# Row maxima of attention on two half arrays at once, with scores and side work in one ring of three banks

## The chip, the core and the metric

The kernel runs on one core of a Trainium2 chip. Its five engines work side by side, each through its own list of instructions: TensorE (PE; its weight loads are PEld) multiplies matrices, VectorE (DVE) and ScalarE (ACT) work element by element, GpSimd (POOL) does the same more slowly and issues indirect transfers, SyncE (SP) issues the other transfers. They meet through semaphores alone. TensorE writes its products to PSUM, memory in banks of 128 x 512 float32. The metric is the device time of one execution in microseconds, the median of several.

## What is computed

A macaron block: half a mixture of experts, attention, and half the same mixture again, over x of 4 x 1024 x 128 in float32.

```python
x = x + 0.5 * ffn(layernorm(x))          # 8 experts, the best 2 for each row
x = x + attention(layernorm(x))
x = x + 0.5 * ffn(layernorm(x))          # the same weights

def attention(x):                        # 16 heads of 8 features
    qkv = (x @ W_qkv.T).reshape(b, n, H, DH).transpose(0, 2, 1, 3)
    score = softmax(einsum('bhif,bhjf->bhij', qkv, qkv) / SQRT_D, axis=-1)
    attn = einsum('bhij,bhjf->bihf', score, qkv)
    return attn.reshape(b, n, F) @ W_o.T
```

Queries, keys and values are the same array. The softmax takes the maximum of each row of scores away before it takes exponentials, so every score is needed once for its row's maximum and once for its exponential.

## The kernel before, in words

The program has three parts: the first mixture of experts (to about 400 us), the attention, and the second mixture (from about 1420 us). The change touches the attention.

**Products in three parts.** A float32 feature is split into three bfloat16 parts (`PARTS`). A head's 8 features become 72 rows (`ROWS`) of an operand: each part of the one side against each of the other. One product of 72 rows so gives scores in float32 precision. The operands of a team of 4 heads lie in `left` and `right`, three sets in turn (`OPERANDS`), and are loaded through DRAM (`sync_prepare` writes the parts and their copies, `sync_operands` loads six pieces a team). Rows 72 to 95 are blank. In rows 96 to 98 `right` holds the row maxima, negated and in three parts, against ones in `left`, so that the second product of the scores comes out with the maximum already taken off.

**Units, slots, blocks.** A slot is one score product: 128 keys against 512 queries (half of the 1024) of one head, 99 rows, into `bank[0]` or `bank[1]` in turn (`tensor_scores`, L1483). ScalarE turns it into exponentials, `probs` (L887). Four slots, one for each head of a team, are a unit. Value products of a unit (`tensor_values`, L1498) follow in the second slot of the next unit: the exponentials against values of 8 features and a column of ones (for the sum), four heads at once on column tiles of 32, summed in `bank[3]` over the 8 units of a half. Two halves are a team: 64 slots, 16 units, called a block here. There are 4 batches of 4 teams: 16 blocks, 1024 slots.

**Maxima.** Ahead of the scores run the maximum products (`tensor_row_max`, L1467): 128 queries against 512 keys, on the full array, twice for all 1024 keys, into one of two pairs of banks (`wide`). VectorE reduces 128 x 1024 to one negated maximum a row (L1225). There are 512 such reductions, two a unit in the long run. A table (`max_upto`) sets how many products follow each slot: 35 before the first slot, two after each slot until a lead of some 81 is reached, then 1, 0, 1, 2.

**Side work.** Everything else is a chore, planned at a slot in the table `chores`, and each engine runs its steps of a chore after its own work of that slot. A *place* brings the maxima of a team into the operands: TensorE transposes them (L1513), ScalarE copies them out of PSUM (L937), VectorE splits them into three parts (`vector_place`, L1293 and L1296), SyncE sends them to DRAM and back into `right`. A *finish* ends a half: ScalarE copies `bank[3]` (L910), TensorE transposes it (L1519), VectorE divides by the sums (L1240, L1242). *Rows* multiplies a finished half batch with W_o (L1525, L1532) and VectorE adds it to x (L1249). *Prepare* makes the next batch's operands, *route* begins the second mixture for a batch that is done, both partly on GpSimd. All of it shares one bank, `bank[2]` (`SideBank`): a filling waits until the one before is emptied. Before the first team VectorE blanks `right` and ScalarE `left`.

Of the kernel before, what the change touches and what calls it, by code (L numbers as in the profile page):

```python
# [23 lines left out]
class SideBank:  # L24
# [3 lines left out]
    def __init__(self, psum, filled, by_act, by_dve):  # L28
        self.psum, self.filled = psum, filled
        self.by = {"act": by_act, "dve": by_dve}  # L30
        self.place, self.emptied, self.last = {}, {}, None
        self.counts = {"act": 0, "dve": 0}
        self.before = {}

    def plan(self, name, emptier):
        assert name not in self.place, name
        self.place[name] = len(self.place) + 1
        self.before[name] = self.last
        self.counts[emptier] += 1
        self.last = self.emptied[name] = (self.by[emptier], self.counts[emptier])  # L40

    def full(self, name):
        return self.filled, self.place[name]

    def empty_before(self, name):
        return self.before[name]


def build_macaron(nc, x, w_qkv, w_o, ln_g, ln_b, router_w, eg, eb, w1, b1, w2, b2, wo, bo, out):
# [31 lines left out]

    PARTS = 3
    ROWS = DH * PARTS * PARTS
    MROWS = -(-ROWS // 32) * 32
    KROWS = MROWS + PARTS
    TEAM = 4
    TEAMS = HEADS // TEAM
# [15 lines left out]
    with stack:  # L103
# [116 lines left out]
        neg_max = sbuf("att_neg_max", [P, 2, 2, TEAM, HT], owner=minding)  # L220
        max_rest = sbuf("att_max_rest", [TEAM * BT, P], owner=minding)
        max_parts = sbuf("att_max_parts", [TEAM * BT, 2, PARTS, P], BF16, minding)
# [11 lines left out]
        q_dram = nc.dram_tensor("q_parts_dram", [B, P, PARTS, N], BF16)  # L234
        q_copies_dram = nc.dram_tensor("q_copies_dram", [B, PARTS, P, PARTS, N], BF16)
# [40 lines left out]
        blank_dve = semaphore("blank_by_dve")  # L276
        blank_act = semaphore("blank_by_act")
# [4 lines left out]
        operands_in = [semaphore(f"operands_in{s}") for s in range(OPERANDS)]  # L282
        max_out = semaphore("max_parts_out")
        max_in = [semaphore(f"max_in{s}") for s in range(OPERANDS)]
        maxed = semaphore("row_max_scores")
        reduced = semaphore("row_max_reduced")
        max_split = semaphore("max_split")
        scored = semaphore("scores")
        exp_done = semaphore("exp_done")
# [4 lines left out]
        route_bank = [SideBank(bank[b], semaphore(f"route_full{b}"), semaphore(f"route_emptied{b}"), None)  # L294
                      for b in range(B)]
        att_bank = SideBank(bank[2], semaphore("side_full"), semaphore("side_by_act"), semaphore("side_by_dve"))
# [58 lines left out]
        def route_fillings(job):  # L355
            yield 3, ("turn", 0)
            if job[3] > 4:
                yield 4, ("turn", 4)
            yield 5, ("logits",)
            yield 9, ("tally",)  # L360

        for job in JOBS[:B]:
            for _, name in route_fillings(job):
                route_bank[job[1]].plan((job, *name), "act")


        LEAD = 4
        PLACE_LAG = 2
# [8 lines left out]
        def max_steps(slot):  # L377
            return range(max_upto[slot - 1] if slot else MAX_FIRST, min(max_upto[slot], MAX_STEPS))

        def max_of(step):  # L380

            n, keys = divmod(step, 2)
            i, n = divmod(n, TEAM * BT)
            g, n = divmod(n, TEAM * HT)
            j, t = divmod(n, HT)
            return i, g, j, t, keys


        PLACINGS = [(0, 0, 1), (0, 1, 1)] + [(i, 0, 2) for i in range(1, NTEAM)]

        def placing_ready(n):
            i, g, many = PLACINGS[n]
            return i * TEAM * BT + (g + many) * TEAM * HT
# [7 lines left out]

        for n in range(len(PLACINGS)):
            due = 2 * placing_ready(n) + PLACE_LAG
            slot = next((s for s in range(NSCORES) if max_upto[s] >= due), NSCORES)
            if MAX_FIRST >= due:
                first_chores.extend(("place", n, k) for k in range(4))
            else:
                for k in range(4):
                    plan(slot + k, "place", n, k)
        for i in range(NTEAM):  # L410
            b, team = divmod(i, TEAMS)
            for half in range(2):
                at = i * TURN + (half + 1) * BT * UNIT + 1
                for k, wait in enumerate((1, 5, 7)):
                    plan(at + wait, "finish", (i, half), k)
                if team == TEAMS - 1:
                    for k, wait in enumerate((9, 10, 13, 15)):
                        plan(at + wait, "rows", (b, half), k)
            if team == 0 and b + 1 < B:
                plan(i * TURN + 2, "mix", b + 1, 0)  # L420
                for k, wait in enumerate((21, 23, 26, 46, 48, 50, 52, 54, 56, 58, 60, 62, 88, 90, 92, 94, 96)):
                    plan(i * TURN + wait, "prepare", b + 1, k)
            if team == 0 and b:
                for k in range(ROUTE_STEPS):
                    plan(i * TURN + 98 + (0, 4, 7, 29, 31, 33, 37, 41, 59, 62, 66, 70, 80)[k], "route", JOBS[B + b - 1], k)
# [6 lines left out]
        def fillings(what, which, step):  # L432

            if what == "place" and step == 0:
                yield (what, which), "act"
            elif what == "finish" and step == 1:
# [1164 lines left out]
```

## Time and profile before

| | |
|---|---|
| median of 3 runs | 1672.79 us (1672.79 to 1684.79) |
| profiled execution, its own time | 1673.26 us |
| span of its trace | 1671.5 us |
| PE busy | 1354.1 us (81%) |
| DVE busy | 1200.1 us (72%) |
| ACT busy | 897.3 us (54%) |
| POOL busy | 434.1 us (26%) |
| mean granted TensorE clock | 0.931 of 2.4 GHz |

The page's busy times are of the whole span. Ends of matmuls are modelled and several are in flight at once, so the distance of their starts says more than their length. The clock column of a stretch is the share of 2.4 GHz that was granted on average; the two levels are 1.2 and 2.4 GHz.

### The profile page before, as it was taken

How to read it: one execution, taken by the hardware profiler on the slowest of the kernel's cores; microseconds unless marked ns; L12 is line 12 of the kernel's file. 1: busy time of each engine (PE TensorE's matmuls, PEld its weight loads, DVE VectorE, ACT ScalarE, POOL GpSimd, SP SyncE). 2: the span in 40 equal slices, each digit the busy share in tenths (PEclk: the TensorE clock that was granted, in tenths of full speed). 3: DMA queues.
4: the chain of work that ended last, by engine and by line, in shares of the span. 5: the costliest groups of instructions: out<-in, count | busy, mean ns of one | idle time of the engine just before them, and what ended most of it. 6: DMA issues, size and time to landing. Idle time of an engine off the chain costs nothing.

```text
span 1671.5 us, 21837 instructions
## 1 busy us (share of the span) xinstructions
PE 1354.1 (81%) x6942; PEld 691.0 (41%) x6942; DVE 1200.1 (72%) x2231; ACT 897.3 (54%) x1790; POOL 434.1 (26%) x424
## 2 busy tenths in 40 slices
PE   3620999994568999999899999899998861999993
PEld 2620888883112322233222233223222120888882
DVE  7840788885678788777887778887888043788885
ACT  1100555553234777667666777576776640555552
POOL 2473233332011200012540113320033322233331
PEclk9999999996579999999999999899999875999997
DMA  6012544541610411004110141011100002555544
GB/s 215 23 52 94 197 179 181 197 177 32 155 32 1 131 31 30 18 14 130 30 39 18 30 105 31 10 46 31 30 2 2 26 14 80 189 185 193 184 178 154
DMA packets 69506, 144.73 MB, mean 87 GB/s; under 512 B 12618, under 2 KB 36014, under 8 KB 69104
## 3 DMA queue, kind: packets, MB, share of 16 engines
q1 hardware_dynamic: 60304, 126.39, 23.9%
q0 software_dynamic: 9088, 16.94, 3.1%
q8 instruction: 57, 0.93, 0.2%
q14 instruction: 57, 0.47, 0.1%
HBM read 49.14 MB, written 36.35 MB: 51 GB/s over the span
## 4 chain that ended last, share of the span: by engine, by line
PE 66%; DVE 17%; POOL 5%; issue 5%; ACT 3%; DMA 3%; SPq 2%; ACTq 0%; POOLq 0%; DVEq 0%
PE bank L1498 13%; PE bank L1483 13%; PE wide L1467 10%; DVE att_neg_max L1225 8%; PE bank L1405 6%; PE bank L1407 6%; PE bank L1416 4%; POOL rows_dram L721 4%; PE wide L1416 4%; PE wide L1405 2%; PE wide L1407 2%; ACT att_probs L887 2%; DVE stats L976 1%; PE wide L1367 1%; PE bank L1519 1%
## 5 line engine op out<-in xcount | busy, mean ns | idle before, releaser
L887 ACT ACTIVATE att_probs<-bank 128x512 f32<-128x512 f32 x1024 | 574.6, 598 | 291.0 <-PE bank L1483 284.7
L1225 DVE TENSOR_REDUCE att_neg_max<-wide 128x1 f32<-128x1024 f32 x512 | 602.6, 1219 | 159.7 <-PE wide L1467 159.2
L1483 PE MATMUL bank<-att_right,att_left 99*128 99x512 bf16 x1024 | 399.5, 393 | 25.4 <-ACT att_probs L887 17.4
L1467 PE MATMUL wide<-att_right,att_left 96*128 96x512 bf16 x1024 | 366.2, 398 | 55.3 <-DVE att_neg_max L1225 37.8
L1498 PE MATMUL bank<-att_probs,att_values 128*16 128x512 f32 x2048 | 280.3, 620 | 0.8 <-ACT att_probs L887 0.8
L1483 PEld LDWEIGHTS bank<-att_right,att_left 99*128 99x128 bf16 x1024 | 98.8, 98 | 410.7 <-ACT att_probs L887 341.3
L845 ACT ACTIVATE ffn_silu<-ffn_x2c,ffn_rec 128x256 f32<-128x256 f32 x312 | 158.4, 508 | 159.6 <-DVE ffn_x2c L1150 159.6
L730 POOL DMA_INDIRECT y_dram<-ffn_y,ffn_block_rows x156 | 152.9, 980 | 347.1 <-ACT ffn_y L862 318.8
L1150 DVE TENSOR_SCALAR ffn_x2c<-bank,ffn_rec 128x256 f32<-128x256 f32 x234 | 125.9, 538 | 116.2 <-PE bank L1407 116.2
L1467 PEld LDWEIGHTS wide<-att_right,att_left 96*128 96x128 bf16 x1024 | 100.7, 100 | 166.8 <-DVE att_neg_max L1225 84.0
L721 POOL DMA_INDIRECT rows_dram<-rows,place_i x128 | 124.4, 972 | 130.0 <-DVE rows L1083 92.9
L1405 PE MATMUL bank<-ffn_block_t,ffn_rec 128*128 128x256 f32 x468 | 142.3, 386 | 1.1 <-ACT ffn_block_t L813 1.1
L1407 PE MATMUL bank<-ffn_block_t,ffn_rec 128*128 128x256 f32 x468 | 141.5, 384 | 0.0
L1160 DVE SCALAR_TENSOR_TENSOR ffn_hidden<-bank,ffn_rec,ffn_silu 128x256 f32<-128x256 f32 x234 | 111.5, 477 | 14.4 <-ACT ffn_silu L845 14.4
L696 POOL TENSOR_TENSOR rstd<-shifted,minus_half 128x8 f32<-128x8 f32 (+1 forms) x18 | 27.8, 1547 | 316.0 <-DVE shifted L999 240.0
L1367 PE MATMUL wide<-identity,ffn_block_rows 128*128 128x128 f32 x156 | 31.0, 281 | 96.0 <-DMA ffn_block_rows<-rows_dram 94.5
L1407 PEld LDWEIGHTS bank<-ffn_block_t,ffn_rec 128*128 128x128 f32 x468 | 90.5, 193 | 12.8
L1405 PEld LDWEIGHTS bank<-ffn_block_t,ffn_rec 128*128 128x128 f32 x468 | 84.3, 194 | 10.1 <-ACT ffn_block_t L813 1.9
L813 ACT COPY ffn_block_t<-wide 128x256 f32<-128x256 f32 x78 | 27.5, 353 | 94.8 <-PE wide L1367 94.8
L1416 PE MATMUL bank<-ffn_hidden,ffn_rec 128*128 128x256 f32 x312 | 75.1, 384 | 2.1 <-DVE ffn_hidden L1167 2.1
L741 POOL TENSOR_TENSOR rstd<-shifted,minus_half 128x8 f32<-128x8 f32 x4 | 6.6, 1659 | 265.1 <-DVE shifted L1265 265.1
L1416 PE MATMUL wide<-ffn_hidden,ffn_rec 128*128 128x256 f32 x312 | 74.0, 380 | 1.8 <-DVE ffn_hidden L1167 1.8
(182 smaller groups left out, 1317.7 us busy)
## 6 DMA issues: line engine op xcount, KB each, us to landing
ffn_rec<-record SPq DMA_DIRECT2D x78, 776.5 KB
ffn_block_rows<-rows_dram SPq DMA_DIRECT2D x78, 130.0 KB
att_left<-q_parts_dram SPq DMA_DIRECT2D x48, 192.0 KB
att_right<-q_copies_dram SPq DMA_DIRECT2D x48, 192.0 KB
q_copies_dram<-att_parts SPq DMA_DIRECT2D x12, 576.0 KB, 7.8
record<-in_L_ffn_W SPq DMA_DIRECT2D x16, 256.0 KB, 6.8
last_y<-y_dram SPq DMA_DIRECT2D x8, 512.0 KB, 7.9
y_dram<-ffn_y,ffn_block_rows POOLq DMA_INDIRECT x156
```

The lines of the kernel that those rows point to most:

```text
L721: G.indirect_dma_start(rows_dram[k_ffn][:, :], bass.IndirectOffsetOnAxis(ap=r.place_i[:, k, t:t + 1], axis=0), r.rows[:, t, k, :], None).t ...
L730: G.indirect_dma_start(y_dram[k][:, :], bass.IndirectOffsetOnAxis(ap=block_rows[:, i % SLOTS, r, GOES:GOES + 1].bitcast(I32), axis=0), y[: ...
L845: S.activation(silu[:, n % 2, :], x2c[:, n % 2, :], ACT.Silu, bias=rec[:, i % SLOTS, BIAS2 + c:BIAS2 + c + 1]).then_inc(silu_done, 1)
L887: S.activation(probs[:, slot % PROBS, :], bank[slot % 2][:, :], ACT.Exp, scale=SCALE).then_inc(exp_done, 1)
L1150: V.tensor_scalar(x2c[:, n % 2, :], chunk_bank[n % 4][:, 0:BLOCK], rec[:, s, CLIP_LO + c:CLIP_LO + c + 1], rec[:, s, CLIP_HI + c:CLIP_HI + ...
L1225: V.tensor_reduce(out=neg_max[:, i % 2, g, j, t:t + 1], in_=wide[n % 2][:, :], axis=AX.X, op=ALU.max, negate=True).then_inc(reduced, 1)
L1405: TE.matmul(both[:, 0:BLOCK], rec[:, s, W2 + c * P:W2 + (c + 1) * P], block_t[:, m % 2, :], start=True, stop=True)
L1407: TE.matmul(both[:, BLOCK:2 * BLOCK], rec[:, s, W1 + c * P:W1 + (c + 1) * P], block_t[:, m % 2, :], start=True, stop=True).then_inc(chunke ...
L1416: last = TE.matmul(y_bank[n % 2], rec[:, s, WO + c * F:WO + (c + 1) * F], hidden[:, n % 2, c, :], start=(c == 0), stop=(c == HC - 1))
L1467: score = TE.matmul(wide[n % 2][:, keys * HALF:(keys + 1) * HALF], left[0:MROWS, s, j, at:at + P], right[0:MROWS, s, j, keys * HALF:(keys ...
L1483: TE.matmul(bank[slot % 2][:, :], left[0:KROWS, s, j, kt * P:(kt + 1) * P], right[0:KROWS, s, j, half * HALF:(half + 1) * HALF], start=Tru ...
L1498: last = TE.matmul(bank[3][j * VS:j * VS + VW, :], values[:, b % 2, kt, team * TEAM + j, :], probs[:, (UNIT * n + j) % PROBS, :], start=(k ...
```

## The change

A team's four heads are now laid out as two pairs. The operands of the first two heads keep rows 0 to 71. Those of the last two are moved to rows 56 to 127, with the rows below them blank, so that 64 of their rows fill the upper half of the partitions. A head's maximum takes the 64 rows that fit (the product of the third parts is left out of it). One unit of maxima is now two products of 64 rows each, one head on rows 0 to 63 and the other on rows 64 to 127, for 128 queries and one half of the keys, into the two banks of a `wide` pair. VectorE reduces both to 128 x 2, and after 16 of them takes the smaller of the two key halves (L1293 of the changed kernel). A place now serves one half: 32 of them in place of 17.

The two banks of the scores and the side bank become one ring of three, `Banks`. Every filling, score or side work, takes the next bank in the planned order, and waits for the emptying of the filling three before it. The split of the maxima moves from VectorE to GpSimd, except the first part, which ScalarE now casts itself. Blanking moves to GpSimd. 26 reductions come before the first slot, then one follows each second slot until all are done. The operands are loaded in 19 pieces a team in place of 6, straight from the parts, without the copies. The number of rows in the scores is 75 for the first pair and 128 for the second.

```diff
-class SideBank:
+class Banks:
...
     def empty_before(self, name):
-        return self.before[name]
+
+        at = self.place[name] - len(self.banks)
+        return self.emptied[self.order[at]] if at >= 0 else None
...
-    MROWS = -(-ROWS // 32) * 32
-    KROWS = MROWS + PARTS
+    MAIN = ROWS - DH
+    KLOW = ROWS + PARTS
+    HIGH = P - MAIN
+    LEAST_AT = HIGH - DH
+    MAX_AT = (ROWS, LEAST_AT - PARTS)
...
-        att_bank = SideBank(bank[2], semaphore("side_full"), semaphore("side_by_act"), semaphore("side_by_dve"))
+        att_bank = Banks(bank[0:3], semaphore("bank_full"), semaphore("emptied_by_act"), semaphore("emptied_by_dve"))
...
-        MAX_STEPS = 2 * NTEAM * TEAM * BT
-        MAX_FIRST = TEAM * BT + PLACE_LAG + 1
+        HALF_UNITS = PAIR * HT * 2
+        MAX_UNITS = 2 * NTEAM * HALF_UNITS
+        PLACE_LAG = 10
+        MAX_FIRST = HALF_UNITS + PLACE_LAG
         max_upto, done = [], MAX_FIRST
-        STEPS_AFTER = [1, 0, 1, 2]
         for slot in range(NSCORES):
-            done += 2 if done < TURN + 1 + LEAD * UNIT + slot - slot % UNIT else STEPS_AFTER[slot % UNIT]
-            max_upto.append(done)
+            done += slot % 2
+            max_upto.append(min(done, MAX_UNITS))
...
+        first_chores.extend(("place", 0, k) for k in range(4))
+        for n in range(1, PLACINGS):
+            slot = next(s for s in range(NSCORES) if max_upto[s] >= min((n + 1) * HALF_UNITS + 2, MAX_UNITS))
+            for k in range(4):
+                plan(slot + k, "place", n, k)
...
-                for k, wait in enumerate((1, 5, 7)):
+                for k, wait in enumerate((1, 5, 6)):
                     plan(at + wait, "finish", (i, half), k)
...
+        def pool_blank(s):
+            if s < 2:
+                pool_settle(G.memset(values[:, s, :, :, :], 0.0))
+                G.memset(values[:, s, :, :, DH:DH + 1], 1.0).then_inc(values_blanked, 1)
+            G.memset(left[0:HIGH, s, PAIR:TEAM, :], 0.0)
+            G.memset(right[0:HIGH, s, PAIR:TEAM, :], 0.0).then_inc(blanked, 1)
+
+        def pool_place(n):
+            mine, rest = max_parts[:, n % 2, :, :], max_rest[:, :]
+            G.wait_ge(max_taken, n + 1)
+            G.wait_ge(*att_bank.emptied["place", n])
+            for k in range(1, PARTS):
+                pool_settle(G.tensor_tensor(rest, rest, mine[:, k - 1, :], ALU.subtract))
+                last = G.tensor_copy(mine[:, k, :], rest)
+                if k < PARTS - 1:
+                    pool_settle(last)
+            last.then_inc(max_split, 1)
...
-            S.copy(max_rest[0:many, :], att_bank.psum[0:many, 0:P]).then_inc(att_bank.by["act"], 1)
+            maxima = att_bank.bank(("place", n))[0:TEAM * HT, 0:P]
+            S.copy(max_rest[:, :], maxima).then_inc(max_taken, 1)
+            S.copy(max_parts[:, n % 2, 0, :], maxima).then_inc(att_bank.by["act"], 1)
...
+            V.tensor_reduce(out=neg_part[:, h % 2, keys, p::PAIR, t],
+                            in_=wide[n % 2][:, :].rearrange("p (k n) -> p k n", k=PAIR), axis=AX.X, op=ALU.max,
                             negate=True).then_inc(reduced, 1)
+            if n % HALF_UNITS == HALF_UNITS - 1:
+                V.wait_ge(reduced, n + 1)
...
+            for k, (rows, j) in enumerate(((slice(0, MAIN), p), (slice(HIGH, P), PAIR + p))):
+                score = TE.matmul(wide[n % 2][:, k * HALF:(k + 1) * HALF], left[rows, s, j, at:at + P],
+                                  right[rows, s, j, keys * HALF:(keys + 1) * HALF], start=True, stop=True)
+            score.then_inc(maxed, 1)
...
-            if slot >= 2:
-                TE.wait_ge(exp_done, slot - 1)
+            if att_bank.empty_before(("score", slot)):
+                TE.wait_ge(*att_bank.empty_before(("score", slot)))
+            rows = slice(0, KLOW if j < PAIR else P)
```

How the order moves shows best around a finish. On TensorE before, at the third finish (L1483 score, L1467 maximum product, L1498 value products, L1519 the finish's transposes; the names in brackets are the semaphores that an instruction waits for):

```order
L1498 MATMUL bank3<-att_probs,att_values 16x512 [waits exp_done,value_copied,side_by_act]
L1498 MATMUL bank3<-att_probs,att_values 16x512 x3
L1483 MATMUL bank0<-att_right,att_left 128x512 [waits exp_done]
L1467 MATMUL wide1<-att_right,att_left 128x512 [waits row_max_reduced]
L1519 MATMUL bank2<-identity,att_o_t 128x128 [waits value_copied,side_by_act]
L1519 MATMUL bank2<-identity,att_o_t 128x128 x3
L1483 MATMUL bank1<-att_right,att_left 128x512 [waits exp_done]
L1467 MATMUL wide1<-att_right,att_left 128x512
L1467 MATMUL wide0<-att_right,att_left 128x512 [waits row_max_reduced]
L1483 MATMUL bank0<-att_right,att_left 128x512 [waits exp_done]
L1467 MATMUL wide0<-att_right,att_left 128x512
L1483 MATMUL bank1<-att_right,att_left 128x512 [waits exp_done]
```

The same place now (L1540 score, L1524 the two products of a pair, L1556 value products, L1576 the finish's transposes):

```order
L1556 MATMUL bank3<-att_probs,att_values 16x512 x3
L1540 MATMUL bank0<-att_right,att_left 128x512 [waits emptied_by_act]
L1576 MATMUL bank1<-identity,att_o_t 128x128 [waits value_copied,emptied_by_act]
L1576 MATMUL bank1<-identity,att_o_t 128x128 x3
L1540 MATMUL bank2<-att_right,att_left 128x512 [waits emptied_by_act]
L1524 MATMUL wide1<-att_right,att_left 128x512 [waits row_max_reduced]
L1524 MATMUL wide1<-att_right,att_left 128x512
L1540 MATMUL bank0<-att_right,att_left 128x512 [waits emptied_by_act]
L1540 MATMUL bank1<-att_right,att_left 128x512 [waits emptied_by_dve]
L1524 MATMUL wide0<-att_right,att_left 128x512 [waits row_max_reduced]
L1524 MATMUL wide0<-att_right,att_left 128x512
L1556 MATMUL bank3<-att_probs,att_values 16x512 [waits emptied_by_act]
```

Before, scores alternated between two banks and waited for ScalarE alone, and the transposes had a bank of their own. Now the transposes take a bank of the ring, and the third filling after them, a score, waits for VectorE.

VectorE at that finish now (L1286 reduction of a pair, L1307 and L1309 the finish, L1293 the smaller of the two key halves):

```order
L1286 TENSOR_REDUCE att_neg_part<-wide0 128x2 [waits row_max_scores]
L1286 TENSOR_REDUCE att_neg_part<-wide1 128x2 [waits row_max_scores]
L1307 RECIPROCAL att_inv_sum<-bank1 128x16 [waits bank_full]
L1309 TENSOR_TENSOR att_attn<-bank1,att_inv_sum 128x4x32 [waits dve_own]
L1286 TENSOR_REDUCE att_neg_part<-wide0 128x2 [waits row_max_scores]
L1286 TENSOR_REDUCE att_neg_part<-wide1 128x2 [waits row_max_scores]
L1293 TENSOR_TENSOR att_neg_max<-att_neg_part 128x16 [waits bank_full,row_max_reduced]
```

VectorE comes to the finish after the reduction of `wide1`, the pair that stands on TensorE between the transposes and the waiting score. The order of VectorE's finish after a reduction is as before.

## Rows read from the trace of the kernel before

**Rows 1.** Page, costliest groups: line, engine, operation, shapes, count | busy us, mean ns | idle before, releaser

```profile
L887 ACT ACTIVATE att_probs<-bank 128x512 f32<-128x512 f32 x1024 | 574.6, 598 | 291.0 <-PE bank L1483 284.7
L1225 DVE TENSOR_REDUCE att_neg_max<-wide 128x1 f32<-128x1024 f32 x512 | 602.6, 1219 | 159.7 <-PE wide L1467 159.2
...
L1498 PE MATMUL bank<-att_probs,att_values 128*16 128x512 f32 x2048 | 280.3, 620 | 0.8 <-ACT att_probs L887 0.8
```

**Rows 2.** Busy time by stretches of the attention: first block, undisturbed block, undisturbed stretch, end

```profile
core 0: us, PE busy (x) PEld busy (x) DVE busy (x) ACT busy (x) POOL busy (x), PEclk, DMA share, GB/s
470.50:555.10 84.60, 71.35 (x312) 19.18 (x312) 68.09 (x83) 39.89 (x71) 8.93 (x11) 0.89 0.07 15
604.60:653.40 48.80, 47.32 (x267) 13.23 (x265) 39.79 (x42) 36.23 (x68) 0.00 (x0) 1.00 0.12 26
1104.00:1130.00 26.00, 25.00 (x141) 7.28 (x139) 20.12 (x21) 18.99 (x36) 0.00 (x0) 1.00 0.00 1
1297.00:1363.00 66.00, 54.63 (x274) 12.47 (x274) 14.45 (x58) 44.69 (x85) 14.24 (x15) 0.89 0.05 16
```

**Rows 3.** Timeline of one undisturbed unit: start us, length us, engine, line, operation

```profile
922.05 0.39 PE L1483 MATMUL bank<-att_right,att_left 99*128 99x512 bf16 x1
...
922.37 1.05 PE L1498 MATMUL bank<-att_probs,att_values 128*16 128x512 f32 x8
...
923.35 0.39 PE L1483 MATMUL bank<-att_right,att_left 99*128 99x512 bf16 x1
...
923.58 0.38 PE L1467 MATMUL wide<-att_right,att_left 96*128 96x512 bf16 x1
...
923.78 2.17 ACT L887 ACTIVATE att_probs<-bank 128x512 f32<-128x512 f32 x4 [0.70 <-PE bank L1483]
923.80 0.38 PE L1483 MATMUL bank<-att_right,att_left 99*128 99x512 bf16 x1
...
924.43 2.35 DVE L1225 TENSOR_REDUCE att_neg_max<-wide 128x1 f32<-128x1024 f32 x2 [0.51 <-PE wide L1467]
...
925.24 1.05 PE L1498 MATMUL bank<-att_probs,att_values 128*16 128x512 f32 x8
```

**Rows 4.** Timeline around a finish: copy, transposes, next score, division

```profile
899.82 0.58 ACT L910 COPY att_o_t<-bank 128x512 f32<-128x512 f32 x1
...
902.71 0.60 PE L1519 MATMUL bank<-identity,att_o_t 128*128 128x128 f32 x4
...
903.15 0.38 PE L1483 MATMUL bank<-att_right,att_left 99*128 99x512 bf16 x1
...
906.06 0.25 DVE L1240 RECIPROCAL att_inv_sum<-bank 128x16 f32<-128x16 f32 x1
906.34 0.29 DVE L1242 TENSOR_TENSOR att_attn<-bank,att_inv_sum 128x128 f32<-128x128 f32 x1
```

**Rows 5.** Timeline around an addition and a place

```profile
913.87 0.68 DVE L1249 TENSOR_TENSOR x_sb<-x_sb,bank 128x512 f32<-128x512 f32 x1
...
914.61 0.28 PE L1513 MATMUL bank<-identity,att_neg_max 128*32 128x128 f32 x1 [2.39 <-DVE x_sb L1249]
...
914.73 0.38 PE L1483 MATMUL bank<-att_right,att_left 99*128 99x512 bf16 x1
```

**Rows 6.** Timeline of the beginning: first reductions, first place, first score

```profile
443.79 20.05 DVE L1225 TENSOR_REDUCE att_neg_max<-wide 128x1 f32<-128x1024 f32 x17 [9.01 <-PE wide L1467]
...
463.08 0.42 PE L1513 MATMUL bank<-identity,att_neg_max 128*16 128x128 f32 x1
...
470.57 0.61 PE L1483 MATMUL bank<-att_right,att_left 99*128 99x512 bf16 x1 [7.07 <-DMA att_right<-max_parts_dram]
```

**Rows 7.** Timeline of TensorE near the end, when no maxima are left

```profile
1305.88 1.05 PE L1498 MATMUL bank<-att_probs,att_values 128*16 128x512 f32 x8
...
1308.74 1.05 PE L1498 MATMUL bank<-att_probs,att_values 128*16 128x512 f32 x8
```

**Rows 8.** Timeline of GpSimd in a route chore

```profile
822.16 10.64 POOL L714 TENSOR_SCALAR rows<-xf,mean_var,rstd 128x256 f32<-128x256 f32 x8
```

More of the change, by code:

```diff
@@ L282, in build_macaron @@
         operands_in = [semaphore(f"operands_in{s}") for s in range(OPERANDS)]
+        ones_in = [semaphore(f"ones_in{s}") for s in range(OPERANDS)]
         max_out = semaphore("max_parts_out")
@@ new lines, in placed_before @@
+        def placed_before(n):
+            return sum(m // 2 % OPERANDS == n // 2 % OPERANDS for m in range(n))
+        def sync_place(n):
+            i, g = divmod(n, 2)
+            s = i % OPERANDS
+            Q.wait_ge(max_split, n + 1)
+            Q.dma_start(max_dram[i, g].rearrange("k j (t q) -> (j t) k q", q=P),
+                        max_parts[:, n % 2, :, :]).then_inc(max_out, 16)
+            Q.wait_ge(max_out, 16 * (n + 1))
+            if i < OPERANDS:
+                Q.wait_ge(blanked, i + 1)
+            for side in range(2):
+                heads = slice(side * PAIR, (side + 1) * PAIR)
+                Q.dma_start(right[MAX_AT[side]:MAX_AT[side] + PARTS, s, heads, g * HALF:(g + 1) * HALF],
+                            max_dram[i, g, :, heads, :]).then_inc(max_in[s], 16)
@@ L670, in pool_program @@
             pool_experts(0)
+            G.wait_ge(combined, HC * BLOCKS)
+            for r in range(YSETS):
+                G.wait_ge(scattered_y[r], y_scatters(BLOCKS, r))
+            pool_blank(0)
             for chore in PREPARED:
+                pool_chore(*chore)
+            pool_blank(1)
+            pool_blank(2)
+            for chore in first_chores:
                 pool_chore(*chore)
@@ L680, in pool_chore @@
                 pool_prepare(which, step)
+            elif what == "place" and step == 2:
+                pool_place(which)
             elif what == "mix":
@@ L795, in scalar_route @@
                 S.wait_ge(*side.full(name))
-                S.copy(r.xf_t[:, at * P:(at + 4) * P], side.psum[:, :]).then_inc(side.by["act"], 1)
+                S.copy(r.xf_t[:, at * P:(at + 4) * P], side.bank(name)[:, :]).then_inc(side.by["act"], 1)
             elif step == 5:
@@ L913, in scalar_chore @@
                 S.wait_ge(*att_bank.full(("rows", which, 0)))
-                S.copy(attn_t[:, half * HALF:(half + 1) * HALF], att_bank.psum[:, :]).then_inc(att_bank.by["act"], 1)
+                S.copy(attn_t[:, half * HALF:(half + 1) * HALF],
+                       att_bank.bank(("rows", which, 0))[:, :]).then_inc(att_bank.by["act"], 1)
             elif what == "prepare" and step in (4, 6, 8, 10):
@@ L1230, in vector_chore @@
                 vector_route(which, step)
-            elif what == "place" and step == 2:
-                vector_place(which)
             elif what == "finish" and step == 2:
@@ L1235, in vector_chore @@
                 b, team = divmod(i, TEAMS)
-                o = att_bank.psum[:, 0:HT * P].rearrange("p (t j d) -> p t j d", t=HT, j=TEAM)
+                o = att_bank.bank(("finish", which))[:, 0:HT * P].rearrange("p (t j d) -> p t j d", t=HT, j=TEAM)
                 V.wait_ge(*att_bank.full(("finish", which)))
@@ L1341, in tensor_route @@
                 for t in range(4):
-                    last = TE.transpose(side.psum[:, t * P:(t + 1) * P], r.xf[:, at + t, :], identity[:, :])
+                    last = TE.transpose(side.bank(name)[:, t * P:(t + 1) * P], r.xf[:, at + t, :], identity[:, :])
                 last.then_inc(side.filled, 1)
@@ L1502, in tensor_chore @@
         def tensor_chore(what, which, step):
-            for name, _ in fillings(what, which, step):
-                if what != "route" and att_bank.empty_before(name):
-                    TE.wait_ge(*att_bank.empty_before(name))
-            side = att_bank.psum
+            for fill, _, name, _ in fillings(what, which):
+                if what != "route" and fill == step:
+                    side = att_bank.bank(name)
+                    if att_bank.empty_before(name):
+                        TE.wait_ge(*att_bank.empty_before(name))
             if what == "route":
```

363 lines of the change are left out of this document (171 added, 192 removed).

## Prediction

> **What bounds the kernel now.** I read the page's table of costly groups first, for the durations and for what ended each engine's idle time [rows 1]. The reader is to see there that the reduction of row maxima, VectorE's largest work, idles 159.7 us and almost always for TensorE. Then the table of stretches [rows 2]: in an undisturbed one (1104 to 1130 us) TensorE is busy 25.00 of 26 us, VectorE 20.12, ScalarE 18.99. So TensorE sets the pace of the attention; its margin over VectorE is about a fifth. Then the timeline of one unit, which is four scores [rows 3]. From one group of value products to the next, 922.37 to 925.24, it takes 2.87 us. Starts of full-array products of 512 columns lie 0.22 apart (923.58 to 923.80). Score to value products takes 0.32 (922.05 to 922.37), so entering the 32-column tiles costs 0.10, and the value products hold TensorE 0.98 until the next score. ScalarE needs 2.17 for the four exponentials and VectorE 2.35 for the two reductions. A product's result is taken 0.43 after its start (score 923.35, exponential 923.78).
>
> The attention is 256 units, 16 blocks of 16. An undisturbed block takes 48.8 us [rows 2]: 16 x 2.87 = 45.9, and 2.9 for two finishes and a place. The first block takes 84.6, with VectorE busy 68.09 of it: there it makes up its lead over the scores at two reductions a unit more than later. Sums below go against the profiled run's own 1673.26 us, which is 0.5 over the median of 1672.79.
>
> **The pairs.** Each unit had four maximum products at 0.22 on TensorE; now it has two pairs on two half arrays. I take it that the halves of a pair run beside each other, since eight value products of 0.62 each already fit into 1.05 us on column tiles [rows 3]. What the trace lacks is a change between full array and row halves. Its bounds: 0.10, as into the column tiles [rows 3], and nothing, as from the narrow transpose of the maxima to a score, 0.12 for 128 columns that stream about 0.11 in the finish's transposes (0.44 for four) [rows 4, 5]. I take 0.10, because the value products are the only rows here in which several tiles work at once, which is what the pairs do. The Trainium skill, page TensorEngine Tiling (Array Packing), section Tiling Modes, speaks against this change: a change of tiling mode drains the engine. By that rule every change pays, as in the sum; without it the time would be that of the first rival.
>
> A unit is now score, score, pair, values, score, score, pair, with five changes of mode where there were two. With the first score at 0: second score 0.22, pair 0.54, values 0.87 (0.22 + 0.10 + 0.01 for the second half), third score 1.85, fourth 2.07, pair 2.39, next unit 2.72. So 0.44 is saved, 0.30 paid, and the period falls by 0.15. VectorE (2.35) and ScalarE (2.17) still fit. One chain is close behind: third score, 0.43, two exponentials of 0.60 and 0.54 [rows 1, 3], about 0.05 for the semaphore, value products, 0.98 to the third score again: 2.60. That is the floor, whatever the pairs cost.
>
> **The shared ring.** Three banks now hold scores and side work in turn. The finish of a half fills a bank after its third score, and VectorE empties it, in its own order, only after the reduction of the following pair. The third filling after it, a score, needs that bank. Counted from that pair's start: 0.43, reduction 1.18 (half of 2.35), reciprocal 0.25 and product 0.29 with gaps of 0.04 and 0.03 [rows 3, 4], semaphore 0.05: 2.27, while the score was due at 0.54. TensorE stands 1.73 us, and nothing covers that since TensorE is the bound. The transposes cost 0.44 as before [rows 4]. ScalarE's copy of the half's result, 0.58 [rows 4], lies between two exponentials and delays the next value products by 0.48: they have 0.10 to spare in the new unit. A finish so costs 0.44 + 0.48 + 1.73 = 2.65. A place now stands twice a block, with about 0.3 each: 0.12 [rows 5], and two changes. The split on GpSimd and ScalarE's second copy lie beside TensorE; their cover is the 17 scores by which a place precedes its use, 17 x 0.68 = 11.6 us. The first place needed 7.5 from transpose to score (463.08 to 470.57) [rows 6].
>
> An undisturbed block becomes 16 x 2.72 + 2 x 2.65 + 0.6 = 49.4 us: 0.6 **more** than now. For 14 blocks that is +8. The output products (one group a half batch, seven in these blocks) fill a bank that VectorE empties in the same manner, with an addition of 0.68 [rows 5] in place of the division's 0.61: 7 x 1.8 = +12.
>
> **Beginning and end.** VectorE's first reduction stands at 443.79 and the first score at 470.57, after 17 reductions in 20.05 us [rows 6] and a place. Now 26 reductions come first, with the place inside them: 443.8 + 26 x 1.18 = 474.5. Blanking moves to GpSimd and loads of operands become more and smaller; both lie before 443.8, and I put them at 0 with 3 us either way. But VectorE then has its lead. The first block is like a later one, 49.4, and 4 for the next batch's preparation, and 5 for the stretch in which the clock is still at its lower level (granted clock 0.89 over the block) [rows 2]: it ends at 533, where it ended at 555: -22. At the end the last 13 units have no pairs. Now such a unit takes 2.86 (1305.88 to 1308.74) [rows 7]; with a third bank the chain above gives 2.60: 13 x 0.26 = -3.
>
> Sum: +8 + 12 - 22 - 3 = -5, so **1668 us**: the pairs' gain goes to VectorE's slow emptying of shared banks, and what remains is the beginning.
>
> **Rivals.** *Row halves change freely.* For it: the transposes above. The unit then falls to its floor of 2.60. A finish costs 1.83 + 0.44 + 0.58 less the slack of 0.5 that the chain leaves TensorE, 2.35. A block takes 16 x 2.60 + 4.7 + 0.4 = 46.7, 2.1 less than now. 14 x -2.1 + 12 - 24 - 3 = -44, which gives 1629.
>
> *The halves of a pair do not overlap*: the slower side. Place: the two products of a pair. Each pair takes 0.21 longer, 486 pairs outside the beginning, +102: 1770. Against it speaks the overlap of the value products; for it, that no row shows two row halves at once. It decides from 0.05 us a pair, where the kernel comes over 1%.
>
> *The place comes late.* GpSimd works in order, and series like the 10.64 us of 822.16 [rows 8] can stand ahead of a split. The cover is 11.6 - 7.5 = 4.1 us, so a full collision costs 6.5. Four of them in the three batches that prepare and route on GpSimd: +26, 1694.
>
> *The change doesn't do what it says*: the waits of the finish are there only if VectorE reaches it after the reduction. If it mostly comes before, 30 x 1.2 = 36 us go away, 1632, as good as the first rival; I count it there.
>
> **How the numbers follow.** The forecast has 0.50, the first rival 0.27, the second 0.12, the third 0.11. The time is the forecast's, 1668; its own range is 1645 to 1690, from the 3 us at the beginning, half a tenth per mode change (13 us) and the clock. The range of all reaches down to 1612, some 17 under the first rival, and up to 1700, over the third; outside stay the second rival and a tail below, under 0.2. What a measurement of this kernel can tell from no change is 1%: 1656 to 1690. Faster: the first rival and a quarter of the forecast, 0.39. Within: the rest of the forecast, 0.37, and a little of the third rival, 0.40. Slower: the second rival and most of the third, 0.21.
>
> **What would show it.** In the profile after: a unit's value products 2.72 apart (2.60 for the first rival, 3.1 for the second); a pair's two starts within 0.03; score to pair 0.32 and not 0.22; after each finish one score that waits some 1.7 us for VectorE; the first score near 474 with VectorE continuously busy from 444; a first block below 60 us. Wrong would be: the finish's wait short or hidden, a first score after 480, or scores that wait for the loads of maxima at the beginning of a half.

## The result, and the profile after

The changed kernel takes 1690.87 us in the median (1682.87 to 1695.99, 11 runs), the kernel before in the same session 1673.75: a ratio of 1.0084, 95% interval 1.0061 to 1.0108. It is slower by 0.8%, where the forecast said faster by 0.3%. The profiled execution took 1695.2 us, 1693.5 of them span, which is 22.0 more span than before. The sums below go against these two spans; the medians lie 17 apart.

The page's table of groups answers [rows 1]: times, mean, and after the bar the idle time before the group with what ended most of it.

```profile
L1286 DVE TENSOR_REDUCE att_neg_part<-wide 128x2 f32<-128x1024 f32 x512 | 611.3, 1222 | 233.4 <-PE wide L1524 228.9
...
L1540 PE MATMUL bank<-att_right,att_left 75*128 75x512 bf16 (+1 forms) x946 | 329.2, 407 | 89.9 <-DVE att_attn L1309 54.6
```

VectorE still waits for TensorE, 233.4 us instead of 159.7. New is the second line: TensorE is now idle ahead of scores (L1540) for 89.9 us (25.4 before), and 54.6 of that ends with VectorE's division at the finish (L1309). The view of waits gives total, count and longest: 30 waits, 1.8 us in the mean, at the finish, and 7 of 1.5 us at the addition of the output products.

```profile
PE bank L1540 <- DVE att_attn L1309: 54.6, 30, 4.3
...
PE bank L1540 <- DVE x_sb L1316: 10.6, 7, 1.7
```

Most waits of the finish are 1.5 us of idle time. Three are 4.3: there VectorE's operations for a route chore also stand ahead of the division, which the prediction did not count.

The timeline shows one such finish, and further on an undisturbed unit, as in [rows 3, 4]:

```profile
643.98 0.60 PE L1576 MATMUL bank<-identity,att_o_t 128*128 128x128 f32 x4
...
645.05 0.39 PE L1540 MATMUL bank<-att_right,att_left 75*128 75x512 bf16 x1
645.16 1.23 DVE L1286 TENSOR_REDUCE att_neg_part<-wide 128x2 f32<-128x1024 f32 x1 [1.21 <-PE wide L1524]
646.30 0.24 DVE L1307 RECIPROCAL att_inv_sum<-bank 128x16 f32<-128x16 f32 x1
...
646.93 0.39 PE L1540 MATMUL bank<-att_right,att_left 75*128 75x512 bf16 x1 [1.49 <-DVE att_attn L1309]
...
647.57 1.85 PE L1556 MATMUL bank<-att_probs,att_values 128*16 128x512 f32 x8
...
660.42 1.05 PE L1556 MATMUL bank<-att_probs,att_values 128*16 128x512 f32 x8
...
661.95 0.39 PE L1524 MATMUL wide<-att_right,att_left 64*128 64x512 bf16 x2
662.27 0.61 PE L1540 MATMUL bank<-att_right,att_left 75*128 75x512 bf16 x2
...
662.81 0.39 PE L1524 MATMUL wide<-att_right,att_left 64*128 64x512 bf16 x2
663.13 1.05 PE L1556 MATMUL bank<-att_probs,att_values 128*16 128x512 f32 x8
```

The transposes are done by 644.6, but VectorE first reduces the pair of that moment (645.16) and divides only at 646.30; the score of 646.93 comes 1.88 us after the one of 645.05. The undisturbed unit takes 2.71 (660.42 to 663.13); pair to score is 0.32 (661.95 to 662.27), pair to values 0.32 (662.81 to 663.13). And the eight value products right behind the wait take 1.85 us instead of 1.05. The table of stretches says why; the number before the DMA share is the granted clock.

```profile
593.40:642.80 49.40, 44.68 (x265) 11.27 (x273) 39.45 (x40) 35.52 (x71) 2.79 (x8) 1.00 0.09 25
...
642.77:647.57 4.80, 3.31 (x20) 1.09 (x21) 2.85 (x5) 2.84 (x6) 0.00 (x0) 1.00 0.37 114
647.57:651.82 4.25, 4.25 (x19) 0.59 (x17) 2.08 (x2) 1.90 (x4) 0.00 (x0) 0.60 0.20 73
...
540.30:1335.50 795.20, 696.55 (x3854) 180.86 (x3925) 597.20 (x766) 517.32 (x1016) 194.66 (x247) 0.93 0.10 30
```

The unit with the wait takes 4.80, and the one after it 4.25 at a granted clock of 0.60: most of it ran at 1.2 GHz instead of 2.4. That is 1.5 us more than an undisturbed unit, which the wait costs a second time. The last line takes blocks 2 to 15 together, 795.2 us. The kernel before needs 755.7 us for the same blocks, at a clock of 0.98:

```profile
559.30:1315.00 755.70, 701.70 (x3891) 210.17 (x3892) 595.22 (x796) 524.18 (x974) 163.27 (x142) 0.98 0.17 41
```

A granted clock of 0.93 over 795 us means that about 2 x 0.07 of it went by at the lower level. The clock's records in the trace give it exactly: 109 us in these blocks, before 37. Between 530 and 1345 us they list 27 such stretches after and 7 before. Of the 27, 21 begin within 1.5 us behind a wait like the one shown, at a finish or at an addition; the other six stand in three stretches with a route chore, ahead of or in the waits of 4.3 us. Not every wait is followed by a fall: 11 of the 32 that ended at full clock were not.

The first block (84.60 in [rows 2]) is the gain. From its first value products to those of the next block it takes 55.8 us, before 80.2, and it ends at 540.3 instead of 559.3.

```profile
484.50:540.30 55.80, 49.89 (x272) 12.03 (x274) 41.17 (x53) 37.13 (x74) 17.91 (x22) 0.94 0.05 15
```

### The profile page after: what moved, and what is told of

Read it like the earlier page. It is cut to its first block, busy times and chain, and to the rows that moved or that the text cites. A ratio compares the mean times of both kernels' runs of the same rounds, so it can differ in the third digit from the quotient of the medians.

```text
span 1693.5 us, 22203 instructions
## 1 busy us (share of the span) xinstructions
PE 1321.3 (78%) x6879; PEld 654.5 (39%) x6957; DVE 1183.0 (70%) x2171; ACT 876.4 (52%) x1834; POOL 494.4 (29%) x562
## 4 chain that ended last, share of the span: by engine, by line
PE 63%; DVE 15%; issue 6%; ACT 5%; POOL 5%; DMA 2%; SPq 2%; another core or an unknown queue 1%; ACTq 0%; POOLq 0%; DVEq 0%
PE bank L1556 14%; PE bank L1540 12%; PE wide L1524 7%; DVE att_neg_part L1286 6%; PE bank L1461 6%; PE bank L1463 6%; POOL rows_dram L800 4%; PE bank L1472 4%; PE wide L1472 4%; ACT att_probs L962 3%; PE wide L1461 2%; PE wide L1463 2%; DVE stats L1050 1%; PE wide L1424 1%; PE bank L1576 1%
## 5 line engine op out<-in xcount | busy, mean ns | idle before, releaser
L1286 DVE TENSOR_REDUCE att_neg_part<-wide 128x2 f32<-128x1024 f32 x512 | 611.3, 1222 | 233.4 <-PE wide L1524 228.9
L962 ACT ACTIVATE att_probs<-bank 128x512 f32<-128x512 f32 x1024 | 559.3, 601 | 313.8 <-PE bank L1540 259.6
L1540 PE MATMUL bank<-att_right,att_left 75*128 75x512 bf16 (+1 forms) x946 | 329.2, 407 | 89.9 <-DVE att_attn L1309 54.6
L1556 PE MATMUL bank<-att_probs,att_values 128*16 128x512 f32 x2048 | 291.4, 642 | 11.2 <-ACT att_probs L962 11.1
L1524 PE MATMUL wide<-att_right,att_left 64*128 64x512 bf16 x1024 | 213.2, 414 | 44.3 <-DMA att_right<-q_parts_dram 24.2
L1540 PEld LDWEIGHTS bank<-att_right,att_left 75*128 75x128 bf16 (+1 forms) x1024 | 81.3, 98 | 412.6 <-ACT att_probs L962 220.3
L749 POOL TENSOR_TENSOR att_max_rest<-att_max_rest,att_max_parts 16x128 f32<-16x128 f32 x64 | 26.7, 418 | 554.8 <-ACT att_max_parts L1011 552.3
L1524 PEld LDWEIGHTS wide<-att_right,att_left 64*128 64x128 bf16 x1024 | 49.6, 94 | 235.1 <-issue 150.6
```

The source lines that it names most:

```text
L962: S.activation(probs[:, slot % PROBS, :], att_bank.bank(("score", slot))[:, :], ACT.Exp, scale=SCALE).then_inc(att_bank.by["act"], 1)
L1286: V.tensor_reduce(out=neg_part[:, h % 2, keys, p::PAIR, t], in_=wide[n % 2][:, :].rearrange("p (k n) -> p k n", k=PAIR), axis=AX.X, op=ALU ...
L1524: score = TE.matmul(wide[n % 2][:, k * HALF:(k + 1) * HALF], left[rows, s, j, at:at + P], right[rows, s, j, keys * HALF:(keys + 1) * HALF] ...
L1540: TE.matmul(att_bank.bank(("score", slot))[:, :], left[rows, s, j, kt * P:(kt + 1) * P], right[rows, s, j, half * HALF:(half + 1) * HALF], ...
L1556: last = TE.matmul(bank[3][j * VS:j * VS + VW, :], values[:, b % 2, kt, team * TEAM + j, :], probs[:, (UNIT * n + j) % PROBS, :], start=(k ...
```

## The experiments

The kernel before was measured again beside each set of runs: 1679.23 us for the first four experiments, 1675.81 for the next four, 1681.47 for the last. Ratios are to these; a few us between runs of different sets are not told apart by their times alone.

The first four start from the changed kernel. **VectorE empties first** (the plan's due times alone):

```
-  for k, wait in enumerate((1, 5, 6)):        # finish
+  for k, wait in enumerate((1, 5, 5)):
-  for k, wait in enumerate((9, 10, 13, 14)):  # rows
+  for k, wait in enumerate((9, 10, 13, 13)):
```

> One edit to the changed kernel: VectorE empties the finish's bank one slot earlier, ahead of the next pair's reduction, and the output products' bank likewise. Theory 1 (a score waits in the ring for VectorE's late emptying, and TensorE's clock then falls): the 1.88 us between two scores at a finish shrinks to under 0.8, the 54.6 us and 10.6 us that scores wait for L1309 and L1316 go below 15 together, the 27 half-clock stretches between 530 and 1345 us fall to about 10, and the time falls by 60 to 90 us, to 1600 to 1630. Rival A (the half-array pairs themselves let the clock fall): the waits go, the half-clock stretches stay near 27, and the gain is 45 us or less, 1645 to 1660. Rival B (the pairs' mode changes cost the time, the ring's waits are covered): 1680 to 1695.

Measured: 1606.73 us, ratio to the kernel before 0.9573 (0.9549 to 0.9598). Timeline of a finish:

```profile
632.15 0.60 PE L1576 MATMUL bank<-identity,att_o_t 128*128 128x128 f32 x4
...
632.79 0.26 DVE L1307 RECIPROCAL att_inv_sum<-bank 128x16 f32<-128x16 f32 x1 [0.67 <-PE bank L1576]
...
633.22 0.60 PE L1540 MATMUL bank<-att_right,att_left 75*128 75x512 bf16 x2
633.33 2.36 DVE L1286 TENSOR_REDUCE att_neg_part<-wide 128x2 f32<-128x1024 f32 x2
```

The division now stands ahead of the reduction, and the two scores of 633.22 follow one another without a wait. The waits at L1309 fall from 54.6 us to 2.5:

```profile
PE bank L1540 <- DVE att_attn L1309: 2.5, 3, 0.9
```

those at L1316 from 10.6 to 0.3, and blocks 2 to 15 take 84 us less, at a clock of 0.98:

```profile
536.70:1247.90 711.20, 669.23 (x3926) 179.30 (x3930) 595.08 (x766) 512.82 (x1016) 194.54 (x247) 0.98 0.11 33
```

The waits alone were 65 us (54.6 and 10.6), so they are not the whole gain: the stretches at the lower level between 530 and 1345 us fall from 27 to 8. Theory 1 holds, rivals A and B fall.

**TensorE kept busy through the wait.** The stall stays, but work that nobody needs fills it:

```
...
+  if emptied[0] is att_bank.by["dve"] and n < MAX_UNITS:
+      TE.wait_ge(reduced, n - 1)
+      for _ in range(7):
+          TE.matmul(wide[n % 2][:, 0:HALF], left[rows, ...], right[rows, ...], start=True, stop=True)
   TE.wait_ge(*emptied)
```

> The changed kernel with seven more matmuls (128 x 512, the score's own operands, into the next pair's PSUM buffer, which the pair overwrites) ahead of each score that waits for VectorE's emptying; the wait itself stays. Added work of 7 x 40 x 0.22 = 60 us, nearly all inside the waits. Theory 1 (the idle 1.9 us is what lowers the clock): half-clock stretches between 530 and 1345 us fall from 27 to 12 or fewer, the units after a finish take 2.7 instead of 4.25 us, and the time falls by 10 to 30 us, to 1660 to 1680, although TensorE does more. Rival A (the clock falls whatever fills the gap): 27 stretches, the time equal or up to 15 us longer, 1690 to 1706.

Measured: 1665.40 us, ratio 0.992 (0.9894 to 0.9946). Timeline and stretches of the finish that was shown above:

```profile
643.37 0.39 PE L1547 MATMUL bank<-att_right,att_left 75*128 75x512 bf16 x1
...
643.60 1.67 PE L1544 MATMUL wide<-att_right,att_left 75*128 75x512 bf16 x7
...
645.25 0.39 PE L1547 MATMUL bank<-att_right,att_left 75*128 75x512 bf16 x1
...
645.90 1.05 PE L1563 MATMUL bank<-att_probs,att_values 128*16 128x512 f32 x8
```

```profile
641.10:645.90 4.80, 4.80 (x28) 1.70 (x28) 2.85 (x5) 2.84 (x6) 0.00 (x0) 1.00 0.38 112
645.90:648.60 2.70, 2.70 (x18) 0.62 (x16) 1.98 (x2) 1.67 (x4) 0.00 (x0) 1.00 0.19 68
...
540.20:1305.70 765.50, 725.28 (x4163) 199.31 (x4164) 596.62 (x766) 515.89 (x1016) 194.06 (x247) 0.98 0.10 31
```

The score waits just as long (643.37 to 645.25, 1.88), the unit is 4.80 as before, but the next one takes 2.70 at full clock instead of 4.25 at 0.60. The stretches at the lower level fall from 27 to 6. So it is the idle time of TensorE that lets the clock fall, not the half arrays. Of the 39.5 us that blocks 2 to 15 lost, this run gives 29.7 to the clock (795.2 to 765.5, one profile each; the medians lie 25.5 apart).

**The ring alone undone:** scores take turns on two banks, side work has the third.

```
-  att_bank = Banks(bank[0:3], ...)
+  score_bank = Banks(bank[0:2], ...)
+  att_bank = Banks([bank[2]], ...)
...
```

> The ring alone is undone: scores take turns on two banks, all other work has the third bank for itself, as before the change; pairs, half units, GpSimd's split and blanks stay. Theory 1: no score waits for VectorE any more, the half-clock stretches fall to about 10, the blocks lose 60 to 90 us; the first prepare, one bank again, gives back about 5: 1610 to 1640. Rival A (half-array pairs let the clock fall): 1645 to 1665 with the stretches near 27. Rival B (pairs' mode changes): 1685 to 1700.

Measured: 1695.92 us, ratio 1.0105 (1.0081 to 1.0129). Here theory 1 missed the time by 56 us, though not what it said of waits and clock: no score waits for VectorE's emptying any more, 12 stretches at the lower level are left of 27, and the granted clock over the span is 0.935 instead of 0.913. What it overlooked is in the timeline of an undisturbed unit, and in the waits:

```profile
608.61 1.05 PE L1558 MATMUL bank<-att_probs,att_values 128*16 128x512 f32 x8
609.59 0.60 PE L1542 MATMUL bank<-att_right,att_left 128*128 128x512 bf16 x2
610.02 2.17 ACT L963 ACTIVATE att_probs<-bank 128x512 f32<-128x512 f32 x4 [1.03 <-PE bank L1542]
610.13 0.39 PE L1526 MATMUL wide<-att_right,att_left 64*128 64x512 bf16 x2
...
610.67 0.88 PE L1542 MATMUL bank<-att_right,att_left 75*128 75x512 bf16 x2 [0.15 <-ACT att_probs L963]
...
611.80 1.05 PE L1558 MATMUL bank<-att_probs,att_values 128*16 128x512 f32 x8
```

```profile
PE bank L1542 <- ACT att_probs L963: 45.0, 176, 0.6
```

With two banks the score behind a pair waits for the first exponential (610.02 to 610.67), its successor for the second, and a unit takes 3.19 (608.61 to 611.80). The third bank for scores is worth 0.48 us in an undisturbed unit. What the late emptying and the clock cost is of the same size in all (84 us, as the version that empties first shows), so taking both away changes little.

**GpSimd's later blanks after the split:**

```
+  G.wait_ge(split_done, 1)
   pool_blank(1)
   pool_blank(2)
```

> GpSimd's blanks of the second and third operand sets and second value set wait until VectorE has split the first queries. Theory (GpSimd's memsets slow VectorE's eight normalisations from 2.1 to 7.75 us): they take 2.1 to 2.5 us in all again, the split ends some 5 us earlier, the first reduction starts near 446.5 instead of 451.95, and the time falls by 4 to 7 us, to 1684 to 1687. Rival (the eight are slow for another reason): 7.7 us stay, no change, 1688 to 1693.

Measured: 1685.66 us, ratio 1.0046 (1.0027 to 1.0064). That interval meets the changed kernel's at its edge, so the time alone does not settle it; the timelines do. First the changed kernel with its first reduction and first score, which answer to [rows 6], then this one:

```profile
410.99 1.79 POOL L739 MEMSET att_values<- 128x2048 f32 x1
411.06 7.75 DVE L1337 TENSOR_SCALAR att_xh<-x_sb,mean_var,rstd 128x128 f32<-128x128 f32 x8 [1.79 <-POOL rstd L820]
...
451.95 1.23 DVE L1286 TENSOR_REDUCE att_neg_part<-wide 128x2 f32<-128x1024 f32 x1 [21.27 <-PE wide L1524]
...
480.00 1.04 PE L1540 MATMUL bank<-att_right,att_left 75*128 75x512 bf16 x2
```

```profile
411.18 2.14 DVE L1338 TENSOR_SCALAR att_xh<-x_sb,mean_var,rstd 128x128 f32<-128x128 f32 x8 [1.79 <-POOL rstd L821]
...
425.25 1.81 POOL L740 MEMSET att_values<- 128x2048 f32 x1 [14.11 <-DVE att_parts L1348]
...
446.10 4.62 DVE L1287 TENSOR_REDUCE att_neg_part<-wide 128x2 f32<-128x1024 f32 x4 [20.90 <-PE wide L1525]
```

The eight normalisations are back at 2.14 us, and the first reduction stands at 446.10 instead of 451.95, 5.9 us earlier. The Trainium skill, page SBUF — State Buffer, section Who interferes with whom, says that VectorE in some of its faster forms and GpSimd hold a pair of ports by turns, each for a whole instruction. The trace agrees: 7.75 us beside the memsets, 2.14 without them. The same section says that reductions never contend, and the trace agrees there too: in the changed kernel the 127 reductions that run beside a GpSimd operation and the 385 others both take 1.22 us in the mean.

The rest start from the version that empties first (1606.73). **Without overlap of the halves:**

```
-  ((slice(0, MAIN), p), (slice(HIGH, P), PAIR + p))
+  ((slice(0, ROWS), p), (slice(HIGH, P), PAIR + p))
```

> The version that measured 1606.7, but the lower product of each pair takes 72 rows (its 64 and the eight rows of the least part) and so needs the full array; the upper one stays on its half, and the two cannot run side by side. Theory (the overlap of the halves is what pays for the mode changes): a pair holds TensorE 0.21 us longer, the two starts lie 0.3 apart instead of 0.003, a unit takes 3.1 instead of 2.71, 486 pairs: 1680 to 1715. Rival (ScalarE's and VectorE's chain would hold a unit near 2.7 anyway): under 1640.

The lower product then also holds the eight rows of the least part, which the maxima otherwise leave out, so it needs the full array, and there is a change of tiles inside the pair. Measured: 1693.46 us, ratio 1.0103 (1.0074 to 1.0131), so 87 us more than with overlap. In the timeline a pair takes 0.63 (613.18 to 613.81) instead of 0.32, and the unit 3.13 (611.75 to 614.88):

```profile
611.75 1.05 PE L1556 MATMUL bank<-att_probs,att_values 128*16 128x512 f32 x8
...
613.18 0.70 PE L1524 MATMUL wide<-att_right,att_left 72*128 72x512 bf16 x2
613.81 0.61 PE L1540 MATMUL bank<-att_right,att_left 75*128 75x512 bf16 x2
...
614.88 1.05 PE L1556 MATMUL bank<-att_probs,att_values 128*16 128x512 f32 x8
```

The start-to-start distances say what a change of tiles costs: score to the 72-row product 0.216, with no change; 72 rows to the half array 0.313. So 0.10.

**The split back on VectorE** (the four operations of pool_place, as a chore of VectorE):

> The version that measured 1606.7, with the split of the maxima back on VectorE: four small operations a half, about 1.2 us with their semaphores, 31 times, 37 us of VectorE. Theory (VectorE has 0.35 us to spare in a unit of 2.71, so a split is made up over three or four units, but pairs wait in between and a finish behind a split is late): 3 to 20 us longer, 1610 to 1627. Rival (VectorE's spare time takes it whole): 1604 to 1609.

Measured: 1623.74 us, ratio 0.9688 (0.9667 to 0.971): 17 us more, near the upper end of the theory. Timeline:

```profile
482.75 0.27 DVE L1289 TENSOR_TENSOR att_max_rest<-att_max_rest,att_max_parts 16x128 f32<-16x128 f32 x1
...
487.04 1.04 PE L1540 MATMUL bank<-att_right,att_left 75*128 75x512 bf16 x2 [5.81 <-DMA att_right<-max_parts_dram]
...
776.61 2.27 DVE L1290 CAST att_max_parts<-att_max_rest 16x128 bf16<-16x128 f32 x1
...
779.23 0.21 DVE L1290 CAST att_max_parts<-att_max_rest 16x128 bf16<-16x128 f32 x1
```

Seven of the 17 are at the beginning: the first split waits in VectorE's order for all 26 reductions (482.75), and the first score stands at 487.0 instead of 479.9. The cast of 776.61 takes 2.27 us instead of 0.21, beside an operation of GpSimd from 776.30 to 778.80; its unit is 4.33 instead of 2.71, and that happens three times, 5 us in all. The two profiled runs lie 12.9 apart, so in them this is nearly everything; the other 4 us of the medians remain unassigned.

**Both edits together** (empty first, blank later):

> VectorE empties the finish's and the output products' banks a slot earlier (as in the version that measured 1606.7) and GpSimd's later blanks wait for the split (as in the version that measured 1685.7, 5.2 below the changed kernel). The two act in different stages, so the gains add: 1606.7 - 5.2 = 1601.5, with 2 either way. Rival (the later blanks delay the second operand set or the values): 1604 to 1610.

Measured: 1600.19 us (1598.34 to 1602.61), ratio 0.9551 (0.953 to 0.9573). That is within 2 us of the 1601.5 expected, but the time alone does not show that the gains add: the interval overlaps with that of emptying first alone (0.9549 to 0.9598), and the kernel before ran 3.4 us faster beside this set. The traces do show it: the first score stands at 473.6 instead of 479.9, and the spans differ by 6.6 (1596.6 and 1603.2).

**Half of the first loads on ScalarE's queue,** on top of both edits; and then the **second team's loads behind the first pair** as well (a wait of SyncE on `maxed` ahead of them):

> The last version with one more edit: of the first team's operand loads ScalarE's queue issues the ten for the upper row half, so SyncE issues eleven instead of twenty-one. Theory (the number of load issues on one queue, 0.45 to 0.7 us each, sets the first reduction): the first reduction comes 4 to 6 us earlier than in the last version, and the time falls by as much, to 1595 to 1598. Rival (the transfers, not their issues, take the time): first reduction within 1.5 us, 1600 to 1603.

> The version with ScalarE's queue issuing half of the first team's loads, and SyncE's loads for the second team now wait for the first pair, instead of following directly. Theory (the second team's transfers, issued from 437.8 us on, hold up the first team's, so that the shorter issue brought nothing): the first reduction comes 2 to 5 us earlier than 445.8, at 441 to 444, and the time is 1594 to 1597. Rival (the first team's own transfers end when they end): first reduction within 1 us of 445.8, the time 1597 to 1601.

Measured: 1598.54 us, ratio 0.9546 (0.9525 to 0.9568), and 1598.96 us, 0.9523 (0.95 to 0.9546): neither differs from 1600.19. The first time lies between the ranges of theory and rival, so the first reduction decides: 445.80 with two queues and 444.90 in the last run, where both edits alone had it at 445.57. Timeline of the first pair with both edits alone, then of the last run:

```profile
444.91 1.03 PE L1525 MATMUL wide<-att_right,att_left 64*128 64x512 bf16 x4 [22.56 <-DMA att_right<-q_parts_dram]
```

```profile
436.11 1.42 SPq L656 DMA_DIRECT2D att_right<-q_parts_dram  x2
444.25 1.03 PE L1534 MATMUL wide<-att_right,att_left 64*128 64x512 bf16 x4 [22.00 <-DMA att_right<-q_parts_dram]
```

The last load is issued by 437.5, where one queue needed until 442.3, but the first pair starts at 444.25 where it stood at 444.91. The writes of the parts ahead of the loads began 0.8 later here (425.84, 425.06), so at most 1.4 of the 4.8 us reach the first pair: the number of issues is not what sets it. Nor do the second team's loads, which are not issued before 444.89 here. Both theories fall. What the rivals say, that the loads' own transfers set the first pair, is what is left, but no run shows it directly; why they last some 7 us behind the last issue was not tried.

## Why the prediction was wrong

- **The pairs: right.** Score to pair, pair to score and pair to values each carry 0.10, the halves start 0.003 apart, a unit takes 2.71 (forecast 2.72). The undisturbed block takes 49.4 (49.4). Rival one (2.60 a unit) is out. Rival two did not occur, but its price stands: without overlap 87 us more (102 forecast).
- **The finish: right, away from route chores.** Its units take 3.13 and 4.80, 2.51 more than two undisturbed ones (2.65 forecast), and the wait is VectorE's late emptying: a score 1.88 us behind the one before instead of 0.22, 1.66 late (1.73 forecast). Three finishes beside a route chore wait 4.3.
- **The step that failed: blocks 2 to 15, "+8" and "+12".** They came out at +39.5 together, where +20 was forecast. The sum priced each wait at its own length and had no term for the clock of the work behind it; the clock stood in the range alone, without a figure. With the clock held up, the same kernel gives 765.5 - 755.7 = +9.8, less than the forecast's 20; the other 29.7 are work at 1.2 GHz, mostly the unit after a wait. The profile before had a trace of it that I did not follow: its clock was 0.98 and not 1.00 in these blocks, and each of its own seven falls begins about where a gap ends, between products whose starts lie 2.8 to 3.1 us apart. The Trainium skill, page TensorE: Matmul & The Clock Gate, section A second HAM failure mode: psum-queue depth-cycling, says that short pauses between groups which cycle through PSUM banks can make the clock swing. The trace agrees, as far as 21 of the 27 falls begin right behind a wait for a bank of the ring.
- **The beginning: one term failed, the sum nearly held.** "0 with 3 us either way" for blanks and loads was 8.2: the first reduction stands at 451.95. GpSimd's memsets beside VectorE are 5.9 of it (446.10 without); the other 2.3 stand between the split and the first pair, where the parts are written and loaded, and were not taken apart. The first score came at 480.0 (474.5), the first block ended at 540.3, 19 earlier than before (22 forecast).
- **The end:** the last block took 51.0 after 49.3, +1.7 instead of -3: its first two units, behind the last block's finish, take 4.81 and 5.44 where they took 3.04 and 2.87, the second at a granted clock of 0.69. An undisturbed unit there takes 2.64 after 2.87, near the 2.60 forecast.
- **The sum:** -19.0 + 39.5 + 1.7 = +22.2, against 22.0 between the spans. Rival three did not occur: no score waits for the loads of maxima behind the first. So the step that failed lost 19.5, the end 4.7 and the beginning 3, against the forecast of -5.

Where the gain went is now in numbers. Beside the version that empties first, the overlap of the halves is worth 87 us (with the change of tiles inside the pair that goes with it), the third bank for scores about 89 (1695.92 - 1606.73, though the finish's due time differs too), the split on GpSimd 17. Two due times took 84 back.

## What to carry to other kernels

When two engines share a ring of buffers, look at what the emptying engine does first in its own order: one instruction in front of the emptying stops the engine that fills. And price a wait of TensorE twice, once for its length and once for what it does to the clock of the work behind it; a run in which useless products fill the wait separates the two. And work that moves to GpSimd is not free where VectorE's normalisations and casts run beside it: here eight of them took 7.75 us instead of 2.14.

## What the runs showed of the hardware

- TensorE idle for 1.5 us, between two scores 1.88 us apart, was often followed by a fall of the granted clock to 1.2 GHz in the next unit (0.60 over 4.25 us): 21 of 27 falls began within 1.5 us behind such a wait. With seven products in the gap the clock stayed at 1.00 there, and 6 falls were left.
- Eight VectorE normalisations of 128x128 took 7.75 us beside GpSimd's memsets and 2.14 without; a cast of 16x128 took 2.27 instead of 0.21 us beside a GpSimd operation of 2.5 us. Reductions from PSUM took 1.22 with and without one beside them.
- A change between the full array and 64-row halves costs 0.10 us at 2.4 GHz, each way: starts lie 0.32 apart instead of 0.22. Two 64-row products on the two halves start 0.003 us apart.
